# Routing of a mixture of experts: second-layer work in pieces, the maximum on TensorE and VectorE, four experts' slots moved into the expert stage

**Trace summary.** How to read it: one execution, slowest core, us unless ns; L and a number is a source line. 1 busy time by engine, 2 the same in 40 slices (tenths; PEclk the granted TensorE clock), 3 DMA queues, 4 the chain that set the end, 5 groups by cost and what they waited for, 6 DMA issues and landing times. The chain is left out here.

```text
span 877.7 us, 18209 instructions
## 1 busy us (share of the span) xinstructions
PE 796.1 (91%) x6116; PEld 695.0 (79%) x6116; DVE 604.8 (69%) x1470; ACT 462.4 (53%) x1001; POOL 461.9 (53%) x498
## 2 busy tenths in 40 slices
PE   6889999999999999999999786867889999838997
PEld 5678888888888888888898675767778888737996
DVE  4677677776676776767676645864488889506996
ACT  4465665555566555555655534530355555405663
POOL 0365556556555654655655633422136777524665
PEclk9999999999999999999999986985799999967999
DMA  6401112102111110110110007100334455426652
GB/s 220 133 1 61 35 39 72 50 14 72 48 33 50 60 59 12 60 59 15 57 37 25 14 25 272 53 12 25 129 118 121 131 139 131 55 30 186 200 180 96
DMA packets 51933, 68.57 MB, mean 78 GB/s; under 512 B 8752, under 2 KB 46120, under 8 KB 50728
## 3 DMA queue, kind: packets, MB, share of 16 engines
q1 hardware_dynamic: 45735, 59.51, 21.0%
q0 software_dynamic: 6144, 8.39, 5.4%
HBM read 51.11 MB, written 16.78 MB: 77 GB/s over the span
## 5 line engine op out<-in xcount | busy, mean ns | idle before, releaser
L635 POOL TENSOR_TENSOR a_prob<-a_prob,a_negmax 128x480 f32<-128x480 f32 x128 | 123.7, 988 | 203.1 <-DVE a_negmax L806 203.1
L578 ACT ACTIVATE a_prob<-a_prob,a_rstd_b 128x240 f32<-128x240 f32 x256 | 112.9, 490 | 81.9 <-POOL a_prob L635 80.3
L643 POOL TENSOR_TENSOR a_prob<-a_prob,a_rden 128x480 f32<-128x480 f32 x128 | 123.8, 989 | 1.6 <-DVE a_rden L816 1.6
L677 DVE TENSOR_TENSOR a_otl<-ap_pv,a_oth 128x512 fp32r<-128x512 f32 x64 | 44.2, 691 | 111.2 <-ACT a_oth L569 111.2
L797 DVE TENSOR_TENSOR a_prob<-ap_sim,a_bias 128x480 f32<-128x480 f32 x128 | 77.6, 647 | 6.2 <-PE ap_sim L432 6.2
L432 PEld LDWEIGHTS ap_sim<-a_kt,a_qt 64*128 64x128 f32 x1024 | 62.1, 187 | 23.8 <-issue 22.7
L338 PE MATMUL ap_job<-a_xth,a_wqhi 128*128 128x256 f32 x256 | 77.3, 302 | 2.8 <-ACT a_v L539 1.7
L445 PE MATMUL ap_t<-ident,a_prob 128*120 128x128 f32 x512 | 69.6, 278 | 9.4 <-POOL a_prob L643 9.4
L806 DVE TENSOR_REDUCE a_negmax<-a_prob 128x4 f32<-128x480 f32 x128 | 76.8, 641 | 0.0
L814 DVE TENSOR_REDUCE a_den<-a_prob 128x8 f32<-128x960 f32 x64 | 73.1, 1142 | 1.9 <-POOL a_prob L643 1.9
L432 PE MATMUL ap_sim<-a_kt,a_qt 64*128 64x120 f32 x1024 | 73.9, 284 | 0.0
(11 more groups left out here) (300 smaller groups left out, 2265.9 us busy)
## 6 DMA issues: line engine op xcount, KB each, us to landing
expert_raw<-in_we SPq DMA_DIRECT2D x8, 1536.0 KB, 7.4
a_xt<-in_xt SPq DMA_DIRECT2D x16, 256.0 KB, 3.4
a_xin<-in_x SPq DMA_DIRECT2D x16, 256.0 KB, 4.1
a_xres<-in_x SPq DMA_DIRECT2D x16, 256.0 KB, 2.8
x<-a_x SPq DMA_DIRECT2D x16, 256.0 KB, 4.0
xn<-a_xn SPq DMA_DIRECT2D x16, 256.0 KB, 2.2
l_x<-x SPq DMA_DIRECT2D x16, 256.0 KB, 3.2
l_xr<-x SPq DMA_DIRECT2D x16, 256.0 KB, 2.7
```

The source lines that it names most:

```text
L578: last = nc.scalar.activation(ap, ap, ACT.Exp, scale=rstd_x[b.par][:, t:t + 1])
L635: nc.gpsimd.tensor_tensor(ap, ap, negmax[g % 2][:, odd, :].unsqueeze(2).to_broadcast([P, TT * 2, J]), ALU.add).then_inc(shifted, 1)
L643: nc.gpsimd.tensor_tensor(ap, ap, rden[g % 2][:, odd, :].unsqueeze(2).to_broadcast([P, TT * 2, J]), ALU.mult).then_inc(normed, 1)
```

**Starting point.**

| | us |
|---|---|
| median of 3 runs | 878.63 (875.33 to 879.86) |
| the profiled execution's own time | 879.54 |
| its span in the profile | 877.7 |
| TensorE busy (matmuls) | 796.1 |
| VectorE busy | 604.8 |
| ScalarE busy | 462.4 |
| GpSimd busy | 461.9 |

**Computes.**

```
scores = (x_flat @ Wg.T).T                       # 8 x 4096
top_vals, token_idx = top_k(scores, capacity)    # capacity = 4096 / 8 = 512
token_w = softmax(top_vals, axis=-1)
xg = x_flat[token_idx]
h = silu(einsum('eic,ehc->eih', xg, W1)) * einsum('eic,ehc->eih', xg, W3)
y = einsum('eih,ech->eic', h, W2) * token_w[..., None]
out = zeros_like(x_flat).at[token_idx.reshape(-1)].add(y.reshape(-1, c))
```

**Change tried.**

- The search for the limits: the fill jobs are cut into shares of three matmuls, handed out to the rounds by a list of numbers (THREES); the folds of the weights go in halves. Five matmuls on the identity are added to round 0.
- The experts' maximum is taken from the turned scores on VectorE, spread by a matmul of TensorE in round 4, and reduced in round 6; GpSimd's reduction over partitions is gone.
- The one-hots, slot matmuls and slots of experts 4 to 7 move from routing into the expert stage, beside the first two experts. `found` and `quarter`, the operands that spread the slots, are now float16.
- The second expert's up weights are split in routing (the last three low quarters on GpSimd at the start of the expert stage). The split contexts that stood in that expert's up buffers stand in the down weights' buffers.
- GpSimd's low parts and ScalarE's high parts come in another order; the load of the value bias moves to the expert stage; GpSimd no longer waits in routing until the first gather has landed, the users of those tokens do.

```diff
-        OF = ((0, 1), (1, 4), (4, 8))
+        OF = ((0, 1), (1, 4))
-        found = [sb(f"found{n}", [32 * (hi - lo), hi - lo, 16]) for n, (lo, hi) in enumerate(OF)]
+        found = [sb(f"found{n}", [32 * (hi - lo), hi - lo, 16], F16) for n, (lo, hi) in enumerate(OF)]
-        ctxh, ctxl = ring(up_h[1]), ring(up_l[1])
+        ctxh, ctxl = ring(down_h), ring(down_l)
-        FILL = ((), ("fold0",), ("fold1",), ("columns", "v0"), ("v1", "v2"),
-                ("fold2", "v3"), ("k0", "w0"), ("k1",), ("w1", "v4"), ("v5", "k2"), ("w2", "v6"), ("v7", "k3"), ("w3", "v8"),
-                ("k4",), ("w4", "v9"), ("v10", "v11"), ("w5",),
-                ("k5",), ("v12", "v13", "k6", "w6", "v14"), ("v15", "k7", "w7"))
+        EARLY = (("warm",), ("fold00",), ("fold01",), ("columns0",), ("columns1", "peak"), ("fold10",), ("fold11",), (), (), ("fold20",), ("fold21",))
+        THREES = (0, 0, 0, 0, 0, 0, 1, 4, 5, 2, 2, 6, 5, 6, 5, 6, 4, 3, 15, 7, 9)
+        SHARES = {"v": 2, "k": 4, "w": 2}
+        names = ["v0", "v1", "v2", "v3", "k0", "w0", "k1", "w1"]
+        for i in range(2, PAIRS):
+            names += [f"v{2 * i}", f"v{2 * i + 1}", f"k{i}", f"w{i}"]
...
@@ GpSimd, routing
+            pool.wait_ge(counted, ROUNDS + 1)
+            lower_expert(4)
-            pool.wait_ge(max_set, 1)
-            nc.gpsimd.partition_all_reduce(expert_max[:, :], pmax[:, :], P, bass.bass_isa.ReduceOp.max).then_inc(max_all, 1)
             pool.wait_ge(slots_set, 1)
...
-            pool.wait_ge(first_gathered, 16 * QT)
@@ TensorE, routing
+            def spread_peaks():
+
+                pe.wait_ge(max_set, 1)
+                nc.tensor.matmul(v_ps[1][:, 0:P], peak[:, 0:1].to_broadcast([P, P]), ident[:, :], start=True, stop=True).then_inc(max_all, 1)
...
             one_hots(1, cnt_ps[0])
+            fill(ROUNDS + 3)
             spread_out(1, cnt_ps[1])
+            pe.wait_ge(slots_set, 1)
             pe.wait_ge(grown_sum, 1)
-            pe.wait_ge(slots_set, 1)
             nc.tensor.matmul(sum_ps[:, 0:E], onesf[:, :], gsum[:, :], start=True, stop=True).then_inc(grown_sum, 1)
-            one_hots(2, fold_ps)
-            pe.wait_ge(slots_set, 2)
-            spread_out(2, cnt_ps[1])
@@ ScalarE, routing
+            for part in (5, 6, 7):
+                lead_expert(part)
@@ VectorE, routing
+                if n == 2:
+                    V.tensor_reduce(peak[:, :], turned[:, :], AX.X, ALU.max).then_inc(max_set, 1)
+                if n == 6:
+                    dve.wait_ge(max_all, 1)
+                    V.tensor_reduce(expert_max[:, :], v_ps[1][:, 0:P].rearrange("p (e r) -> p e r", e=E), AX.X, ALU.max).then_inc(max_set, 1)
...
-            one_hots(0)
+            one_hot(0)
+            one_hot(1)
             dve.wait_ge(consts, OWN)
+            own_blocks(0, fold_ps)
+            read_slots(0, sum_ps)
+            one_hot(2)
+            one_hot(3)
...
-            one_hots(1)
+            one_hot(4)
             own_blocks(1, cnt_ps[0])
             read_slots(1, cnt_ps[1])
-            one_hots(2)
+            one_hot(5)
...
-            own_blocks(2, fold_ps)
-            read_slots(2, cnt_ps[1])
@@ experts: GpSimd
             gather(0, 1)
+            for part in range(4 - FIRST_LOW, 4):
+                w, cols = part // 2, slice((part % 2) * HID, (part % 2 + 1) * HID)
+                nc.gpsimd.tensor_tensor(up_l[1][:, w, cols], wraw[1][:, w, cols], up_h[1][:, w, cols].bitcast(F32),
+                                        ALU.subtract).then_inc(up_lo, 1)
@@ experts: TensorE
+            def late_one_hots():
+                pe.wait_ge(late.onehot, 3)
+                for t in range(NT):
+                    last = nc.tensor.matmul(y_ps[0][:, 0:64], late.A[:, :, :, t].rearrange("p e a -> p (e a)"),
+                                            late.C[:, :, :, t].rearrange("p e b -> p (e b)"), start=t == 0, stop=t == NT - 1)
+                last.then_inc(late.gathered, 1)
+
+            def late_spread():
+                pe.wait_ge(late.found_set, 3)
+                for g in range(4):
+                    last = nc.tensor.matmul(y_ps[1][:, 0:4 * QT], late.quarter[:, 96 - 32 * g:96 - 32 * g + P],
+                                            late.found[:, :, 4 * g:4 * g + 4], start=g == 0, stop=g == 3)
+                last.then_inc(late.spread, 1)
...
-                up(i, c)
+                if first_pair and c == 1:
+                    up(i, c, range(1))
+                    late_spread()
+                    up(i, c, range(1, HT))
+                else:
+                    up(i, c)
                 if c == 0:
                     turn(i, 1)
                 elif not (isinstance(i, int) and i == E // 2 - 1):
                     turn(i + 1, 0)
+                if first_pair and c == 0:
+                    late_one_hots()
@@ experts: VectorE
             rest(0, 0)
+            late_one_hot(2)
+            late_one_hot(3)
...
+                    if first_pair and c == 1 and m == 0:
+                        late_slots()
...
                 score(i, c)
+                if first_pair and c == 0:
+                    late_own_blocks()
```

More of the change, by code:

```diff
@@ L6 @@
+import itertools
+from collections import namedtuple
 from contextlib import ExitStack
@@ L45 @@
 ).split()
+Late = namedtuple("Late", "low high values_of token_of own quarter A C found ranked onehot gathered found_set spread slots_set first_gathered")
 class Batch:
@@ L865, in _, with route @@
             pipeline(dve, block_of)
-def route(nc, io, ident, scores, expert_max, expert_inv, second, weights, xn1_dram, slots, xg, steps, flips):
-    gt, keys_m, keys_bias, values, ffn_w, value_bias = second
-    wraw, up_h, up_l, _, _ = weights
+def route(nc, io, ident, scores, expert_max, expert_inv, second, weights, xn1_dram, slots, xg, steps, flips, late):
+    gt, keys_m, keys_bias, values, ffn_w, _ = second
+    wraw, up_h, up_l, down_h, down_l = weights
     PAIRS = B // 2
@@ L1041, in lower_expert @@
                 pool.wait_ge(expert_hi, part + 1)
[L1042 to L1049, removed]
+                e, w, cols = part // 4, part // 2 % 2, slice((part % 2) * HID, (part % 2 + 1) * HID)
+                lower(up_l[e][:, w, cols], wraw[e][:, w, cols], up_h[e][:, w, cols], expert_lo)
             pool.memset(ones[:, :], 1.0).then_inc(consts, 1)
@@ L1074, in _ @@
             pool.memset(keep[:, :, 0, 0:1], 0.0).then_inc(consts, 1)
[L1075 to L1078, removed]
             pool.wait_ge(consts, NUMBERS)
+            nc.gpsimd.tensor_copy(token_of[:, :], token[:, :]).then_inc(consts, 1)
+            beside(1)
             nc.gpsimd.tensor_copy(values_of[:, :, :], iota[:, :].unsqueeze(2).to_broadcast([P, 32, NT])).then_inc(consts, 1)
[L1081 to L1085, removed]
+            beside(2)
             pool.memset(own[:, :, :], 1.0).then_inc(consts, 1)
@@ L1092, in _ @@
                                pattern=[[32, 4], [0, 16]], channel_multiplier=-1).then_inc(consts, 1)
+            pool.wait_ge(weight_hi, 1)
+            beside(3)
+            lower(wvl[:, :, :], wv_t[:, :, :], wvh[:, :, :], wv_lo)
+            beside(4)
+            lower_context(0)
+            beside(5)
+            lower_context(1)
+            pool.wait_ge(weight_hi, 2)
+            beside(6)
+            lower(gtl[:, :, :], gt[:, :, :], gth[:, :, :], gt_lo)
+            pool.wait_ge(weight_hi, 3)
+            beside(7)
+            lower(w2l[:, :, :], w2b[:, :, :], w2h[:, :, :], w2_lo)
+            beside(8)
+            lower_context(2)
+            beside(9)
+            lower_expert(0)
+            beside(10)
+            lower_context(3)
+            beside(11)
+            lower_expert(1)
+            beside(12)
+            lower_context(4)
             beside(13)
+            lower_expert(2)
+            beside(14)
+            lower_context(5)
+            beside(15)
             lower_expert(3)
-            beside(14)
+            beside(16)
             lower_context(6)
-            beside(15)
+            beside(ROUNDS)
             lower_context(7)
-            pool.wait_ge(max_set, 1)
-            nc.gpsimd.partition_all_reduce(expert_max[:, :], pmax[:, :], P, bass.bass_isa.ReduceOp.max).then_inc(max_all, 1)
+            pool.wait_ge(counted, ROUNDS + 1)
+            lower_expert(4)
             pool.wait_ge(slots_set, 1)
@@ L1114, in mm3, with fold @@
                 return nc.tensor.matmul(out_ap, ll, rh, start=False, stop=stop)
-            def fold(pairs):
+            def fold(pairs, whole=True):
                 for out_ap, terms in pairs:
@@ L1120, in fold, with fold_squares @@
                         last = nc.tensor.matmul(out_ap, lhs, rhs, start=n == 0, stop=n == len(terms) - 1)
-                last.then_inc(folded, 1)
+                if whole:
+                    last.then_inc(folded, 1)
             def cols(t):
                 return slice(t * P, (t + 1) * P)
-            def fold_squares(n):
+            def fold_squares(n, tiles):
```

(162 more changed lines are left out.)

102 lines of the change are left out of this document (33 added, 69 removed).

**Effect.** Change in run time: -1.7%.

The changed kernel takes 862.62 us (861.56 to 863.35), against 878.82 us (875.33 to 879.86) before: a ratio of 0.9834, 95% interval 0.9805 to 0.9863. That is 16.2 us less; 21.6 were forecast. The profiled execution's span falls from 877.7 to 860.7 us, 17.0 us.

The account below looks back on a forecast made before the run. VectorE's serial chain between the first attention and the experts, or a delayed first expert, sets the end. Terms: 5 + 3.5 + 11.7 + 2 - 2 + 2 = 22 us won, giving 857 us, between 849 and 866.

Parts of the forecast that it names:

- the part forecast as the largest: End of routing: slots of experts 4 to 7, 11.7 us behind those of experts 1 to 3, leave the routing.
- The search: Search rounds on VectorE: cutting TensorE's whole fill jobs into pieces wins back about 5 us of 8.5 us lost.
- a second cause of the loss: Search: VectorE held up while GpSimd subtracts, named beside queued counts for most of the 8.5 us; no separate size.
- the two extra reductions: Search: two extra reductions take back part of the gain from cutting the jobs; no separate size.
- The maximum: Limits to scan: maximum known rounds earlier, VectorE no longer stands 4.14 us for GpSimd, scan waits only for counts: 3.5 us.
- The step that failed: Before the second expert: 4.10 us of one-hot matmuls fill TensorE's 3.49 us wait; earlier weight split helps; 2 us won, net.
- the fill: Routing: fill pieces now ahead of the second spread take about 2 us back.
- The way to a slower kernel: Search and first experts: shorter bursts keep TensorE at its lower clock, rounds wait for pieces; about 885 us, chance of slower 0.03.

**Why the forecast of 857 us held in its range and missed in a step.**

- The main cause of the 16.2 us: VectorE's serial path ahead of the experts is shorter, as it waits less and the late slots have left it. From the turned scores to the first expert's first up matmul the traces show 88.00 us before and 69.73 after. Three parts of the change were undone one at a time. With the maximum put back on GpSimd the changed kernel took 868.0 us, 5.3 more; with the old whole jobs and orders put back in the search it took 867.0 us, 4.4 more; with the last four experts' slots put back in routing, the part forecast as the largest, it took 866.2 us, 3.6 more. The runs of the three overlap, so their order is not shown. They add up to 13.3 of the 16.2 us, but about 2 of the 5.3 were not paid by the kernel before. The rest was not undone by itself. For it the traces show 1.67 us less up to the first expert's slots, and with the late slots in routing 35.27 us from the first expert to the third, against 37.56 before: two subtractions of 1.22 us no longer stand on VectorE ahead of the second expert.
- The search was forecast to give about 5 us, by cutting TensorE's whole jobs into pieces, though GpSimd's hold on VectorE was named as a second cause of the loss. The size came out, 44.12 to 39.34 us, but at most half of it by the pieces, which is luck in part. VectorE's waits for counts fell from 7.2 to 4.8 us; a small product of VectorE that GpSimd's subtractions hold up fell from 6.7 to 3.7 us in all, as GpSimd's work stands in another order; the two extra reductions take 0.7 us back. With whole jobs and old orders put back the product took 7.1 us again and the waits only 3.5, so the cutting into pieces is not shown to have won anything.
- The maximum was forecast to give 3.5 us: right, limits to scan fell from 5.88 to 2.38 us. Put back alone it costs more, since GpSimd, in its new order, ends its last subtraction 2.2 us later against the limits.
- Right too that the end of routing would come far earlier, by 11.7 us for the late slots: from the slots of experts 1 to 3 to the first up matmul 15.65 us became 5.29, which is 10.4 us. Not all of that is the move's: the rest of the change shortens the way between the last two slots to 8.87 us even with the late slots in routing.
- The step that failed is the last one: that the moved one-hots would go into TensorE's wait before the second expert, and the first two experts would win 2 us. They lost 2.41 us, 37.56 to 39.97 from the first expert's up matmul to the third's; that is 4.4 of the 5.4 us by which the forecast missed. In the traces of four other kernels that keep the move they lost 0.4 to 1.2 us. The wait did go, 3.49 to 0.48 us. But without the moved work the same kernel needs 35.27 us there, so in these two traces the moved work costs 4.7 us of the 7.8 that it saves in routing. Its 32 matmuls take 4.13 us and leave TensorE at the lower clock level, 0.50 of full speed from 622.20 to 627.46, for the next twelve matmuls at 0.43 us from start to start where 0.23 is the rule: 12 x 0.20 = 2.4 us. Without the moved work the second expert ran at 1.00 from its start. A second wait of 0.58 us, for VectorE, follows in that expert; ahead of it a VectorE subtraction of 0.69 us took 3.32 beside two GpSimd additions of 2.54 us. The forecast filled an idle stretch by busy time and did not ask what the engine's clock would do after it.
- A term was mis-sized: the fill (matmuls for the second layer, nine shares of three) ahead of the second spread, put at 2 us. It runs right after one-hots and takes 5.13 us, at a granted clock of 0.58. With these nine shares ahead of the one-hots they take 3.07 us at 1.00; that kernel took 857.0 us. Its slots of experts 1 to 3 come 3.0 us sooner (11.38 us for 14.40), of which about 2 us are due to the place: other fill matmuls, which were not moved, happened to run faster too. The Trainium skill's page "TensorE: Matmul & The Clock Gate", section "What's actually happening", says that the clock has two levels, 1.2 and 2.4 GHz, and that recent busyness of the engine decides which is granted. The trace agrees on the levels (a granted clock of 0.50 from 622.20 to 627.46 us and of 1.00 from 554 to 574), but here the fall comes within stretches that the profile shows as fully busy (5.14 of 5.14 us).
- The way to a slower kernel, pieces too thin to hold the clock, did not happen in the search: from 554 to 574 us the granted clock is 1.00, as before.

**What to carry to other kernels.**

A wait on the serial engine's path was worth nearly its full length here: the maximum put back lengthened that step by 5.63 us and the kernel by 5.3. But busy time moved into another engine's idle time is not free. Price it by the waits of the place where it lands, and by the speed of the matmuls behind it. In this kernel the small one-hot matmuls stood better behind the dense ones than ahead of dense work on the path, by about 2 us. And when a step gets shorter, look at which of its waits shrank: the search owed as much to the order of GpSimd's work as to TensorE's.

**What was not expected of the hardware.**

- One-hot matmuls (32 of 128x48 or 128x64, float16) count as busy for 5.34 and 4.13 us, yet the granted clock falls to 0.75 and 0.89 within them, and to 0.58 and 0.50 in what follows. The 128x512 matmuls behind them start every 0.43 us, for 0.23 otherwise. The one-hots themselves take as long at either level: 32 of 128x64 took 4.10 us at 0.50 before and 4.13 at 0.89 after. Behind the first and smallest group (32 of 128x16) the clock was 0.50 to 0.60 in four of the changed kernels and 1.00 in two, so what decides it stays open.
- A VectorE product of two SBUF operands took 4.39 us instead of 0.42 while GpSimd ran three subtractions of 3.77 us in all; moved away from these it took 0.42 us. In the search a product of 0.16 us took up to 1.19 us beside one subtraction. The Trainium skill's page "SBUF — State Buffer", section "SBUF: two separate sides", says that such an operation and a GpSimd operation that reads SBUF exclude each other for a whole instruction. The trace agrees, and VectorE got no turn between the three.
- GpSimd's reduction over partitions is recorded with 0.39 us, but 5.63 us of issue stand ahead of it (0.40 and 5.66 before): what VectorE waited for is almost all outside the recorded instruction.
